# Second attention of a transformer layer: subtraction of the row maxima on GpSimd, weighted sums over 256 queries, output work by head group

### What does this kernel compute?

```python
# x: (16, 512, 256) fp32; 16 heads of 16
x = x + attn_a(layernorm(x))            # causal, rotary
x = x + ffn(layernorm(x))               # blockwise 4-bit rounding of inputs and weights, then matmuls
x = x + attn_b(layernorm(x))            # the part that changes
x = x + ffn(layernorm(x))

def attn_b(x):
    q, k, v = x @ Wq.T + bq, x @ Wk.T + bk, x @ Wv.T + bv       # split into 16 heads
    scores = q @ k.T / sqrt(16) + pos_bias[:, i - j + 511]      # 512 x 512 for each head
    return (softmax(scores) @ v) @ Wo.T + bo
```

### What does the change do?

A new function `full_attention` takes the place of `attention` for the second attention. The subtraction of the maxima moves from VectorE and ScalarE to GpSimd, in place, and the score buffers in SBUF become a ring of five instead of two rings of four. The weighted sums take two query tiles (256 columns) per matmul, in blocks of two key tiles at two steps out of eight. Copying, transposing and dividing the sums is done once for a group of four heads (four query tiles), not for each unit. The projection of the values is made one batch element ahead into `next_values`, and GpSimd copies it into place. The residual work is split by tile.

```diff
-RING = 4
-LAG = 4
-O_FIRST = 9
-WEIGH_STEP = (0, 1, 2, 2)
+UNIT = 2 * G
+UNITS = STEPS // UNIT
+BRING, SRING, TRING = 5, 4, 2
+TURN_LAG = 4
+F_WEIGH_AT = (14, 14, 18, 18)
+F_COPY_AT, F_TURN_AT, F_UNIT_AT = 27, 29, 30
...
+            def shift(b, n):
+
+                pool.wait_ge(biased_done, at(b, STEPS, n + 1))
+                pool.sem_inc(pool_gate, 1)
+                pool.tensor_scalar(biased[:, ring_slot(n), :], biased[:, ring_slot(n), :], top[:, ring_slot(n):ring_slot(n) + 1],
+                                   None, ALU.subtract).then_inc(shifted, 1)
+
+            def place_values(b, g):
+
+                pool.wait_ge(v_ready, at(b, 2, 2))
+                since(pool, pv_done, at(b, UNITS, 2 * g + 2 - UNITS))
+                pool.sem_inc(pool_gate, 1)
+                pool.tensor_copy(values[:, :, g * G:(g + 1) * G, 0:DH], next_values[:, :, g * G:(g + 1) * G, :])\
+                    .then_inc(placed, 1)
...
             def body(b, kind):
...
+                for s in range(kind.slots):
+                    if kind.runs(s - 1):
+                        shift(b, s - 1)
...
             def bias_max(b, n):
...
+                since(dve, turned, at(b, STEPS, n - ring_back(n) + 1))
...
-            def shift(b, n):
-
-                m = n % STEPS
-                keys = width(m // G)
-                since(dve, turned, at(b, STEPS, n - RING + 1))
-                dve.wait_ge(biased_done, at(b, STEPS, n + 1))
-                dve.tensor_scalar(shifted[:, m % RING, 0:keys], biased[:, m % RING, 0:keys],
-                                  top[:, m % RING:m % RING + 1], None, ALU.subtract).then_inc(dve_shifted, 1)
...
             def turn(b, n):
 
...
+                since(pe, probs_ready, at(b, STEPS, n - TRING + 1))
+                pe.wait_ge(shifted, at(b, STEPS, n + 1))
...
+            def weigh(b, u, k):
+
+                g, half = u // 2, u % 2
                 if k == 0:
...
+                    if half == 0:
+                        since(pe, o_copied, at(b, NG, g))
+                        pe.wait_ge(placed, at(b, NG, g + 1))
+                    pe.wait_ge(probs_ready, at(b, STEPS, (u + 1) * UNIT))
+                for j in range(G):
+                    ins = pe.matmul(o_ps[VW * j:VW * (j + 1), half * 2 * P:(half + 1) * 2 * P],
+                                    values[:, k, g % NG * G + j, :], probs[:, u % 2, k, j, :],
+                                    start=(k == 0), stop=(k == NT - 1), tile_position=(0, VW * j))
+                if k == NT - 1:
+                    ins.then_inc(pv_done, 1)
+
+            def turn_o(b, g):
+
+                pe.wait_ge(o_copied, at(b, NG, g + 1))
+                for t in range(NT):
+                    ins = pe.transpose(misc[:, t * P:(t + 1) * P], o_sb[:, t * P:(t + 1) * P], ident[:, :])
+                ins.then_inc(o_turned, 1)
```

More of the change, by code:

```diff
@@ L196, in finish, with ring_slot, ring_back, full_attention @@
         pe.wait_ge(self.copied, len(self.jobs[0]) + len(self.jobs[1]))
-def attention(nc, name, rotary, x_src, x_dst, scratch, ident, w, vecs, tables, ffn_weights=None):
+STEPS = (H // G) * NT * G
+UNIT = 2 * G
[4 more added lines that the diff above has]
+F_COPY_AT, F_TURN_AT, F_UNIT_AT = 27, 29, 30
+F_USES = (("item", 3, 65), ("turn", None, 13), ("z", 0, 15), ("z", 1, 17), ("item", 0, 21), ("heads", 0, 25),
+          ("heads", 1, 27), ("turn", None, 29), ("out", 0, 33), ("out", 1, 37), ("item", 1, 41), ("turn", None, 45),
+          ("v", 0, 49), ("v", 1, 53), ("item", 2, 57), ("turn", None, 61))
+F_USE_AT = {(kind, n): s for kind, n, s in F_USES if kind != "turn"}
+F_STATS_AT, F_SCALE_AT, F_APPLY_AT = 5, 9, 10
+F_BIAS, F_HIGH, F_REST, F_MIDDLE, F_LOW, F_SAVE = 1, 2, 3, 5, 6, 8
+F_VALUES, F_ADD = 1, 1
+F_STACK_AT = ((34, 50), (66, 74))
+F_STORE_AT, F_RESIDUAL_AT, F_TAKE_AT = 39, 46, 50
+F_PLACE_AT = (1, 3, 6, 14)
+F_TAIL = 40
+def ring_slot(n):
+    return n % STEPS % BRING
+def ring_back(n):
+    return next(d for d in range(1, 2 * BRING) if ring_slot(n - d) == ring_slot(n))
+def full_attention(nc, name, x_src, x_dst, scratch, ident, w, vecs, tables):
     sems = []
@@ L247, in attention @@
[L247 to L259, removed]
+        biased, top = sb("biased", [P, BRING, L]), sb("top", [P, BRING])
@@ new lines, in full_attention @@
+        probs = sb("probs", [P, 2, NT, G, 2 * P])
+        o_sb = sb("o_sb", [P, L])
+        denom = sb("denom", [P, NT, G])
+        heads_out = sb("heads_out", [P, NT, D])
+        heads_t = z[:, :, :].rearrange("p (j a) d -> p j (a d)", j=DT)
+        x_res, res_next = sb("x_res", [P, NT, D]), sb("res_next", [P, NT, D])
+        s_ps = [ps(f"s_ps{i}", [P, L]) for i in range(SRING)]
+        t_ps = [ps(f"t_ps{i}", [P, L]) for i in range(TRING)]
+        o_ps, misc = ps("o_ps", [P, L]), ps("misc", [P, L])
@@ L266, in attention @@
[L266 to L268 removed]
+        proj_done, qk_ready = sem("proj_done"), sem("qk_ready")
         hi_done, rest_done, mid_done, lo_done = (sem(n) for n in ("hi_done", "rest_done", "mid_done", "lo_done"))
@@ L288, in attention @@
         x_dst_v = x_dst.rearrange("b (t p) d -> b p t d", p=P)
[L289 to L310, removed]
+        n_const = 16 * (len(w) + len(vecs) + 2)
         def since(eng, sem, value):
@@ L321, in __init__, with every, uses @@
                 self.first, self.prep, self.tail = first, prep, tail
+                self.slots = F_TAIL if tail else STEPS
             def runs(self, n):
                 return (not self.first) if n < 0 else not self.tail
+            def every(self, s, lag, step):
+                r = s - lag
+                return r // step if r % step == 0 and self.runs(r) else None
             def ahead(self, b, s):
[L332 to L336, removed]
-                return found
+                found = [(b + 1, s)] if self.prep else []
+                if not (self.first or self.tail):
+                    found.append((b, s + STEPS))
+                return found
+            def uses(self):
+                found = []
+                for kind, n, s in F_USES:
+                    if kind == "turn":
+                        if self.runs(s - F_TURN_AT):
+                            found.append((kind, (s - F_TURN_AT) // (G * NT), s, 0))
+                    elif kind in ("heads", "out"):
+                        if not self.first:
+                            found.append((kind, n, s, -1))
+                    elif s >= STEPS:
+                        if not (self.first or self.tail):
+                            found.append((kind, n, s - STEPS, 0))
+                    elif self.prep:
+                        found.append((kind, n, s, 1))
+                return sorted(found, key=lambda use: use[2])
         def bodies(eng, body):
@@ L381, in _ @@
             sp.sem_inc(x_stored, 16)
-            load_x(0)
+            sp.dma_start(x_in[:, :, :], x_src_v[0, :, :, :]).then_inc(x_loaded, 16)
             for dst, src in loads:
                 sp.dma_start(dst, src).then_inc(const_loaded, 16)
[L385 to L397, removed]
+            load_table(0)
@@ L399, in body @@
+            for i in range(2):
+                save_item(0, i)
+            for i in range(2):
+                load_stack(0, i)
+            for g in range(1, NG):
+                load_table(g)
+            for i in range(2, NI):
+                save_item(0, i)
+                load_stack(0, i)
             def body(b, kind):
                 if kind.prep:
-                    sp.wait_ge(res_taken, b + 1)
-                    sp.sem_inc(dma_gate, 1)
                     load_x(b + 1)
-                for g in range(1, H // G if kind.first and not rotary else 0):
-                    load_table(g)
@@ L406, in body @@
[L406 to L425, removed]
-                    sp.wait_ge(scored, at(b, STEPS, STEPS // 2))
-                    sp.sem_inc(dma_gate, 1)
-                    load_stack(b + 1, 0)
-                    save_item(b + 1, 1)
-                    load_stack(b + 1, 1)
-                    sp.wait_ge(stack_loaded[1], at(b, LOADS, LOADS))
-                    sp.sem_inc(dma_gate, 1)
-                    save_item(b + 1, 2)
+                for s in range(kind.slots):
+                    for p, r in kind.ahead(b, s):
+                        for i in range(NI):
+                            if r == F_USE_AT["item", i] + F_SAVE:
+                                save_item(p, i)
+                            if r == F_STACK_AT[i // 2][i % 2]:
+                                load_stack(p, i)
+                    if s == F_STORE_AT and not kind.first:
+                        sp.wait_ge(out_added, at(b, 2, 0))
+                        sp.sem_inc(dma_gate, 1)
+                        sp.dma_start(x_dst_v[b - 1, :, :, :], x_res[:, :, :]).then_inc(x_stored, 16)
@@ L501, in residual @@
-            def residual(b):
-                pool.wait_ge(res_taken, b + 1)
-                since(pool, out_added, at(b, 2, 0))
-                if rotary:
```

(227 more changed lines are left out.)

388 lines of the change are left out of this document (110 added, 278 removed).

### What did one profiled run look like?

One profiled execution on the slowest core, in us unless ns is written; L12 is line 12 of the kernel. 1 busy time (PEld: TensorE's weight loads), 2 busy tenths in 40 slices (PEclk: granted clock), 3 DMA queues, 4 the chain that ended last, 5 costly groups with the idle time before them and its releaser, 6 DMA issues. The chain is left out here.

```text
span 3807.9 us, 86135 instructions
## 1 busy us (share of the span) xinstructions
PE 3416.6 (90%) x25890; PEld 2249.6 (59%) x25890; DVE 3019.7 (79%) x6894; ACT 1985.8 (52%) x3832; POOL 1126.8 (30%) x1225
## 2 busy tenths in 40 slices
PE   2698888888896999995999999999999999799998
PEld 1354444545454777773666666666666666577776
DVE  4677777787865999983888888888888887699997
ACT  1355555555553444433666666666666666344443
POOL 4345554545442333322111111111111110233332
PEclk8899999999998999997999999999999999899999
DMA  2233333333321111115333333333333331111111
GB/s 88 79 107 111 105 112 102 113 101 113 98 90 31 50 46 48 49 41 151 71 63 63 63 63 63 66 67 67 64 67 68 66 66 28 39 48 46 50 47 42
DMA packets 278099, 271.00 MB, mean 71 GB/s; under 512 B 30672, under 2 KB 267088, under 8 KB 277840
## 3 DMA queue, kind: packets, MB, share of 16 engines
q1 hardware_dynamic: 277840, 267.58, 27.8%
HBM read 163.65 MB, written 83.89 MB: 65 GB/s over the span
## 5 line engine op out<-in xcount | busy, mean ns | idle before, releaser
L597 DVE CUSTOM_DVE_ANT_0 b_biased<-b_s_ps,b_table 128x512 f32<-128x512 f32 x1024 | 691.5, 683 | 198.5 <-PE b_s_ps L851 188.3
L745 ACT ACTIVATE b_probs<-b_t_ps 128x512 f32<-128x512 f32 x1024 | 611.2, 597 | 427.8 <-PE b_t_ps L861 427.7
L861 PE MATMUL b_t_ps<-b_flip,b_shifted 128*128 128x128 f32 x4096 | 635.8, 279 | 0.7 <-DVE b_shifted L608 0.4
L861 PEld LDWEIGHTS b_t_ps<-b_flip,b_shifted 128*128 128x128 f32 x4096 | 528.1, 144 | 118.0 <-DVE b_shifted L608 13.9
L1435 DVE TENSOR_REDUCE a_top<-a_first_ps 128x1 f32<-128x512 f32 (+3 forms) x768 | 430.5, 591 | 114.9 <-PE a_first_ps L1669 114.0
L851 PE MATMUL b_s_ps<-b_k_stack,b_q_stack 96*128 96x512 bf16 x1024 | 404.8, 396 | 78.2 <-issue 52.8
L1572 ACT ACTIVATE a_probs<-a_second_ps 128x512 f32<-128x512 f32 (+1 forms) x704 | 359.3, 550 | 151.5 <-PE a_second_ps L1694 149.5
L608 DVE TENSOR_SCALAR b_shifted<-b_biased,b_top 128x512 f32<-128x512 f32 x768 | 433.2, 564 | 0.0
L878 PE MATMUL b_o_ps<-b_probs,b_values 128*32 128x128 f32 x8192 | 388.8, 285 | 0.4 <-ACT b_o_sb L751 0.4
L2186 PE MATMUL f_down<-wd_t,f_h_t 128*128 128x256 f32 x1536 | 354.5, 381 | 12.4 <-DVE f_x_out L2047 7.4
L1667 PE MATMUL a_first_ps<-a_k_stack,a_q_stack 96*128 96x512 bf16 (+3 forms) x1024 | 290.9, 314 | 73.1 <-DVE a_top L1435 69.7
(11 more groups left out here) (180 smaller groups left out, 5869.0 us busy)
## 6 DMA issues: line engine op xcount, KB each, us to landing
qk_parts<-a_parts SPq DMA_DIRECT2D x64, 384.0 KB, 2.5
a_q_stack<-qk_parts SPq DMA_DIRECT2D x384, 64.0 KB, 2.3
a_k_stack<-qk_parts SPq DMA_DIRECT2D x384, 64.0 KB, 2.3
qk_parts<-b_parts SPq DMA_DIRECT2D x64, 384.0 KB, 2.5
b_q_stack<-qk_parts SPq DMA_DIRECT2D x192, 128.0 KB, 4.4
b_k_stack<-qk_parts SPq DMA_DIRECT2D x192, 128.0 KB, 4.6
a_swapped<-a_plain SPq DMA_DIRECT2D x128, 128.0 KB, 2.1
a_x_in<-in_x SPq DMA_DIRECT2D x16, 512.0 KB, 4.6
```

What stands on the lines that cost most here:

```text
L597: dve.tensor_tensor_reduce(out=biased[:, n % RING, 0:keys], in0=s_ps[n % RING][:, 0:keys], in1=table[:, 0 if rotary else head, first:first ...
L745: act.activation(probs[:, u % 2, m % G, 0:keys // P, :], t_ps[m % 2][:, 0:keys].rearrange("p (k q) -> p k q", q=P), ACT.Exp, scale=-1.0 if ...
L861: ins = pe.transpose(t_ps[m % 2][:, k * P:(k + 1) * P], shifted[:, m % RING, k * P:(k + 1) * P], (ident if rotary else flip)[:, :])
```

### What were the times without the change?

| | before |
|---|---|
| median time | 3813.48 us |
| profiled execution, its own time | 3809.57 us |
| its span | 3807.9 us |
| PE, DVE, ACT, POOL busy, of the whole span | 90%, 79%, 52%, 30% |
| in us 2400 to 2500 (second attention): PE, DVE, ACT, POOL busy | 95.95, 82.00, 65.59, 15.66 us of 100 |
| granted TensorE clock in that stretch | 0.97 |

### Faster or slower?

The kernel now needs 10.4% more time.

The changed kernel takes 4207.88 us (median of four runs, 4203.36 to 4213.67); the kernel before takes 3813.07 us in the same comparison. The ratio is 1.1037, with a 95% interval of 1.1018 to 1.1056. It is slower by 395 us, where 83 us of gain were forecast.

A forecast was written before the change was run, and what follows sets the result against it. The prediction took TensorE (PE) to set the pace: 78 us saved on the weighted sums plus 15 us on their transposes, less some 10 us, gave 83 us of gain and 3730 us, with a range of 3670 to 3795 us.

The forecast's parts named there:

- TensorE set the pace before the change: Second attention, us 2000 to 3000: 694 steps of 1.44 us each, paced by TensorE (PE).
- work taken off VectorE shortens nothing by itself: VectorE's large instruction takes 0.68 us of a 1.44 us step; it mostly waits for scores, so moving the subtraction gains nothing alone.
- the price of the subtraction on GpSimd: Subtraction of the row maxima moved to GpSimd: estimated at 0.7 us per step.
- the whole load on GpSimd: GpSimd's subtraction with its old work: about 0.95 us a step, below TensorE's pace.
- this way to lose: GpSimd's subtraction takes 1.3 us beside VectorE's traffic, 1.55 us a step in all: about 3920 us; chance of slower 0.10.
- four steps of lag: Way of the subtraction over GpSimd: a lag of four steps covers GpSimd's work of about 0.95 us a step.
- The saving on the weighted sums: Sums on TensorE over 256 columns: 1.97 us instead of 2.58 per eight steps, 78 us over 128 such stretches.
- the prediction's rival of passes bound by their issue: Sums on TensorE: passes bound by issue, not columns, save nearer half of their 330 us, giving 3660 us; no separate chance.
- the stop of 3.98 us at each loop pass: TensorE's stop at the start of a loop pass: stays as it is, so no gain from it.
- 93 us for sums and transposes: TensorE's expected gain: 78 us from the weighted sums and 15 us from transposing the sums.
- their transposes: Sixteen single transposes of the sums become four blocks: perhaps 1 us less for each of 16 batch elements, 15 us.
- some 10 us: Deduction for GpSimd's queue falling behind where splitting and residual work lie close, and for a longer start and tail.

### Why was the prediction wrong, and what the runs showed?

The main cause: the changed kernel subtracts the row maxima on GpSimd with `tensor_scalar` (one input tile and one scalar for each partition) on 128 x 512 fp32 values, and this takes 1.54 us from start to start, 1578 ns by the trace. With 64 of them and GpSimd's other work a batch element takes 114.5 us, where TensorE had needed 92.2 us (694 steps in 1000 us). GpSimd was 100 of 100 us busy, TensorE 78. With this subtraction alone put back on VectorE and ScalarE, and all the rest of the change kept, the kernel took 3730.08 us instead of 4207.88; before the change it takes 3808.26 in the same comparison.

Point by point:

- That TensorE set the pace before the change, and that work taken off VectorE shortens nothing by itself, was right. After the change VectorE was 45 of 100 us busy and the kernel 395 us slower.
- The step that failed is the price of the subtraction on GpSimd. The prediction named a copy of 1024 columns in 1.04 us and a two-input operation on 512 columns in 1.16 us, and estimated 0.7 us; measured is 1.54 us, more than twice that, and more than either row. The price per column is 2.5 ns beside 0.26 us of fixed cost, from the runs with 256 and 512 columns; the copy has 1.0 ns a column at most. The number of inputs is no measure either: the trace of before has a one-input instruction on GpSimd in the first attention, the causal mask (an affine select), on as many columns, at less than half the price:

```profile
L1327 POOL TENSOR_SCALAR_AFFINE_SELECT a_probs<-a_probs 128x512 f32<-128x512 f32 x256 | 170.4, 672 | 245.0 <-ACT a_probs L1572 245.0
```

- With the estimate of 0.7 us the whole load on GpSimd came to 0.95 us a step, and it was 1.79 us, above TensorE's 1.44. The prediction did name this way to lose, but at 1.3 us and 3920 us, with a chance of one in ten, and laid it on VectorE's traffic. Traffic has next to no part: from start to start the subtraction of the changed kernel took 1.54 us where VectorE was idle beside it and 1.55 us where VectorE was busy all the while. The choice of instruction was the reason. Written with two inputs, the maxima repeated along the row, the same subtraction on GpSimd took 1045 ns and the kernel 3746.61 us, faster than before, yet 16.5 us slower than with the subtraction back on VectorE and ScalarE.
- That four steps of lag cover the way over GpSimd was right where GpSimd kept up: with half of each row subtracted there, 0.90 us a step, TensorE waited 30.0 us in 1000 for it and the kernel took 3705.96 us.
- The Trainium skill bears on this. GPSIMD Engine Reference, "Engine selection", calls one-input operations on this engine roughly line-rate, and its "Elementwise — side-by-side cycle accounting" gives 769 ns as the measured best case for 512 elements. The mask's 672 ns lies near that best case. `tensor_scalar` does not: 1.54 us, and 1.56 us with a constant in place of the scalar from memory, so for this instruction the runs disagree with "roughly line-rate". For two inputs that page's 4497 ns for 2048 elements is about 1.1 us for 512, an estimate from its figure, and the 1.16 us of the splitting of q and k in the trace of before agrees.
- The saving on the weighted sums was right in its size. The prediction put two blocks of 16 passes over 256 columns at 1.97 us where 2.58 us stood, and the trace shows 2.00 us. Less the 0.15 us for a block's start and end, a pass over 256 columns took 0.053 us, twice the 0.026 us of 128 columns, so the prediction's rival of passes bound by their issue falls. (That rival's 3660 us was mis-added: with the passes at their old price two blocks would cost 1.14 us, 184 us less in all and not half of 330 us, which with the other terms gives about 3625 us, outside the stated range.) From the first score to the last the second attention took 1364.0 us with the subtraction put back on VectorE and ScalarE, against 1450.6 before, 87 us less; the prediction had 93 us for sums and transposes. The median of 3730.08 us equals the forecast time by luck, since the parts differ, and it is that of another kernel, one in which GpSimd does not carry the subtraction.
- That the stop of 3.98 us at each loop pass stays was wrong. In the traces of the new program no such stop of TensorE stands. With the subtraction back on VectorE two smaller ones do, once in a pass each: TensorE waits up to 1.9 us for VectorE's division (20.8 us in 1000), and some 18 us before it VectorE stands still for 2.0 us on its own (23.1 us in 1000).
- So the gain with the subtraction back is made of other parts than forecast. Over twelve passes of the loop a batch element went from 92.3 to 85.3 us. Read on TensorE from block start to block start, the sums went from 21.2 to 16.1 us (forecast: 4.9 us less), their transposes from 2.7 to 1.9 (forecast: 1 us less), the stop from 4.1 to 1.9 (forecast: nothing). The transposes of the scores took 2.4 us less, which the forecast did not have. Against that TensorE waits 1.8 us for the subtraction, and its score blocks take 1.4 us more. The first batch element became 12 us longer, which the prediction had as part of "some 10 us".
- The new GpSimd pieces (values copied into place, the residual cut in four) cost 2.9 us of GpSimd for a batch element, which the prediction put at nothing. Where GpSimd sets the pace they add to the loss: the kernel before with only the subtraction moved took 4154.49 us, 53 us less than with the whole change.

### What carries over to other kernels?

Before work is moved to an engine, find a row of that engine with the same instruction (a copy, a mask or a two-input operation did not stand in for it here), and where there is none, say the price is open and compute the time at which that engine would set the pace. Here 1.17 us for the subtraction was the limit (TensorE's 92.2 us a batch element, less 17 us of other work on GpSimd, over 64), between 1.04 us for one form and 1.54 us for another. To keep the whole gain it had to be under 1.07 us, since the new program needs only 85.3 us of TensorE's time. A relief on other engines is worth nothing if the receiver passes the limit, and the savings made beside it vanish in the same wait.

### What did the runs show of the hardware?

- On GpSimd, subtracting one value for each partition from 128 x 512 fp32 took 1578 ns as `tensor_scalar` and 1045 ns as a two-input instruction with the same value repeated along the row. With a second tile in bf16 a two-input instruction took 1162 ns. In place or into a second buffer made no difference (1.54 us from start to start in both).
- A reported duration on GpSimd is not its cost: 1490 ns by the trace stood for 1.56 us from start to start, 1578 ns for 1.54 us.
- VectorE can pay for a busy GpSimd in some of its instructions. Its normalisation of 128 x 256 values (one tensor less and times a scalar) took 406 ns before and 545 ns after, 621 ns with the two-input form, while its large instruction, which reads one input from PSUM, went only from 683 to 691 ns. Beside the subtraction on 256 columns it took 409 ns, although GpSimd was 88 of 100 us busy there, so busy time alone does not tell. The group in the kernel after, us 2000 to 3000:

```profile
L519 DVE TENSOR_SCALAR b_z<-b_x_in,b_mv,b_rstd 128x256 f32<-128x256 f32 x36 | 19.6, 545 | 50.7 <-POOL b_rstd L426 50.7
```

- TensorE's granted clock fell after its stops. In the kernel before, TensorE stood still from us 2501.4 to 2505.4, and the granted clock was 0.50 (the level of 1.2 GHz) from 2504.0 to 2510.6; four transposes took 1.06 us there and 0.60 us later on. With the subtraction back on VectorE the wait was 1.89 us, up to 2491.9, and the clock was 0.50 from 2492.7 to 2495.9. So a stop costs more than its own length. The stretches (busy time of the engines, granted clock, DMA share, GB/s), first before, then with the subtraction back:

```profile
2504.00:2510.60 6.60, 5.23 (x31) 3.23 (x31) 2.50 (x7) 2.80 (x5) 1.15 (x1) 0.50 0.50 80
```

```profile
2492.70:2495.90 3.20, 3.20 (x15) 2.86 (x14) 1.86 (x6) 1.95 (x4) 0.00 (x0) 0.50 0.00 0
```

- The stop at the loop pass goes with an instruction queue, q8, whose lines in the page of before and of after are these (packets, MB, share):

```profile
q8 instruction: 159, 2.61, 0.3%
```

```profile
q8 instruction: 35, 0.57, 0.1%
```

The kernel before and the one with only the subtraction moved have 159 packets and TensorE's stop of about 4 us in each pass; the changed kernel and the four others with the new order of work have 35 and no such stop. In us 2300 to 2600 of the kernel before 30 of these packets fall, one of them inside the stop (2501.4 to 2505.3 us, with the DMA engines 97% busy with other transfers); in the same window of the kernel after there is none. VectorE's own stop with the subtraction back (2471.2 to 2473.2 us) has a packet of the other instruction queue, q14, at its start. An engine that waits there for its own instructions would look like this; that it is the cause was not tried.
